# Decay exponents formed by GpSimd from broadcast rows, with the freed PSUM bank given to the small jobs

**Profile.** How to read it: one execution, slowest core, us unless ns; L and a number is a source line. 1 busy time by engine, 2 the same in 40 slices (tenths; PEclk the granted TensorE clock), 3 DMA queues, 4 the chain that set the end, 5 groups by cost and what they waited for, 6 DMA issues and landing times.

```text
span 1275.6 us, 26467 instructions
## 1 busy us (share of the span) xinstructions
PE 1143.8 (90%) x10320; PEld 891.6 (70%) x10320; DVE 1034.9 (81%) x1913; ACT 780.7 (61%) x1158; POOL 482.0 (38%) x551
## 2 busy tenths in 40 slices
PE   3689989998999899899989998999899889999996
PEld 2556767676776676667666766676667668899995
DVE  5888978897988898888988898889889854676565
ACT  3377567656766676666666666666666663454452
POOL 2032313521351226122613161316132626667765
PEclk9899999999999999999999999999999998999998
DMA  7000000100000000000100010001000031112211
GB/s 236 8 2 3 18 9 2 35 18 10 18 19 17 10 19 19 18 9 19 35 2 9 18 35 5 6 19 35 6 4 19 19 125 34 50 51 82 68 34 50
DMA packets 33051, 38.06 MB, mean 30 GB/s; under 512 B 2692, under 2 KB 31524, under 8 KB 32416
## 3 DMA queue, kind: packets, MB, share of 16 engines
q1 hardware_dynamic: 32496, 35.33, 9.1%
q0 software_dynamic: 432, 1.05, 0.5%
HBM read 28.24 MB, written 9.18 MB: 29 GB/s over the span
## 4 chain that ended last, share of the span: by engine, by line
PE 47%; ACT 21%; DVE 17%; issue 9%; POOL 2%; DMA 2%; SPq 1%; ACTq 0%; POOLq 0%; DVEq 0%
PE p_proj L913 17%; DVE bc L1659 7%; ACT bc L1259 6%; PE p_proj L269 6%; ACT bc L1250 5%; PE p_y L1033 4%; ACT L1259 3%; PE p_d L1003 3%; PE p_g L1017 3%; PE p_g L269 3%; PE p_t L1091 2%; DVE decay L1665 2%; PE p_t L913 2%; ACT decay L1288 2%; PE p_t L1054 1%
## 5 line engine op out<-in xcount | busy, mean ns | idle before, releaser
L1659 DVE SCALAR_TENSOR_TENSOR bc<-p_proj,cw,bc 128x510 f32<-128x510 f32 (+2 forms) x768 | 561.6, 740 | 120.1 <-ACT bc L1250 112.6
L1426 POOL TENSOR_SCALAR_AFFINE_SELECT decay<-decay 128x512 f32<-128x512 f32 x256 | 165.8, 649 | 624.1 <-ACT decay L1288 624.1
L1250 ACT ACTIVATE bc<-p_proj,cb,cw 128x512 f32<-128x512 f32 x256 | 198.4, 775 | 244.7 <-PE p_proj L913 244.7
L913 PE MATMUL p_proj<-xh_hi,w_hi 128*128 128x512 f32 x544 | 242.7, 446 | 22.2 <-DVE bc L1659 12.2
L913 PE MATMUL p_proj<-xh_hi,w_lo 128*128 128x512 f32 x544 | 216.9, 399 | 0.0
L913 PE MATMUL p_proj<-xh_lo,w_hi 128*128 128x512 f32 x544 | 216.1, 397 | 0.0
L1288 ACT ACTIVATE decay<-p_d 128x512 f32<-128x512 f32 x256 | 151.9, 593 | 68.8 <-PE p_d L1003 68.5
L1665 DVE TENSOR_TENSOR decay<-p_g,decay 128x512 f32<-128x512 f32 x256 | 174.2, 681 | 8.7 <-PE p_g L1017 8.5
L1017 PE MATMUL p_g<-bc 64*128 64x128 f32 x2048 | 151.5, 285 | 16.4 <-DVE decay L1665 15.9
L1017 PEld LDWEIGHTS p_g<-bc 64*128 64x128 f32 x2048 | 128.2, 188 | 52.8 <-issue 52.0
L913 PEld LDWEIGHTS p_proj<-xh_hi,w_hi 128*128 128x128 f32 x544 | 103.8, 191 | 67.7 <-DVE bc L1659 22.6
(11 more groups left out here) (174 smaller groups left out, 2089.9 us busy)
## 6 DMA issues: line engine op xcount, KB each, us to landing
bc<-w_tiles SPq DMA_DIRECT2D x4, 1088.0 KB, 12.0
x_in<-u SPq DMA_DIRECT2D x8, 512.0 KB, 3.9
z_raw<-u SPq DMA_DIRECT2D x8, 512.0 KB, 4.2
x_dram<-u_norm SPq DMA_DIRECT2D x8, 512.0 KB, 3.1
x_in<-x_dram SPq DMA_DIRECT2D x8, 512.0 KB, 3.9
bc<-x_dram SPq DMA_DIRECT2D x8, 512.0 KB, 4.8
out<-bc SPq DMA_DIRECT2D x7, 512.0 KB, 3.2
d_mov<-cs_dram SPq DMA_DIRECT2D x64, 12.0 KB
```

The lines of the kernel that those rows point to most:

```text
L913: r = nc.tensor.matmul(out, x, y, start=(k == 0 and m == 0), stop=(last and m == 2))
L1250: nc.scalar.activation(dst, p_proj[m % 2][:], ACT.Identity, bias=cb[:, m:m + 1], scale=cw[:, m, TAPS - 1:TAPS]).then_inc(s_tap3, 1)
L1426: pool.affine_select(out=v, in_=v, compare_op=ALU.is_ge, fill=0.0, base=0, pattern=[[0, NBC], [1, P]], channel_multiplier=-1).then_inc(s_m ...
L1659: nc.vector.scalar_tensor_tensor(out=d3[:, :, shift:], in0=src[:, :, :SEQ - shift], scalar=cw[:, m, w:w + 1], in1=d3[:, :, shift:], op0=AL ...
```

**Old kernel.**

- Time, median of 3 runs: 1276.24 us (1275.63 to 1279.05)
- Time of the profiled execution: 1277.37 us
- Its span: 1275.6 us
- PE busy: 1143.8 us (90%)
- DVE busy: 1034.9 us (81%)
- ACT busy: 780.7 us (61%)
- POOL busy: 482.0 us (38%)
- Mean granted TensorE clock: 0.983

**Computes.**

```python
def _segsum(x):
    T = x.shape[-1]
    cs = jnp.cumsum(x, axis=-1)
    ss = cs[..., :, None] - cs[..., None, :]
    mask = jnp.tril(jnp.ones((T, T), dtype=bool))
    return jnp.where(mask, ss, -jnp.inf)
...
A_cumsum = jnp.cumsum(A, axis=-1)
L = jnp.exp(_segsum(A))
Y_diag = jnp.einsum('bclhn,bcshn,bhcls,bcshp->bclhp', C, B, L, X)
...
Y_off = jnp.einsum('bclhn,bchpn,bhcl->bclhp', C, states, jnp.exp(A_cumsum))
```

**Patch.** The cumulative sums are no longer cut into three bfloat16 parts. They are stored as float32 in DRAM, and each pair of heads is read back as a row broadcast to 128 partitions, into a ring of three pieces (`cs_rows`). GpSimd subtracts a per-token column (`cs_tok`, from one more matmul in the `CSK` job) from the row, writes the exponent to the `decay` ring, and its causal selection now puts -1e30 into the exponent. ScalarE's exponential comes after that, from SBUF and in place, and VectorE's multiplication waits for it. The exponents of the state output (`e_off`) come from broadcast rows in SBUF as well, where a small TensorE job made them before. TensorE no longer has `decay_exponents` and `off_exponents`. The bank `p_d` becomes a third `p_t`, and a job opens when the job three before it has been read out.

```diff
+RING = 3
+PIECES = HEADS // 2
...
-        own = sb("own", [HEADS, XT * P], BF16)
-        cs_rest = y_half[0:HEADS, :]
-        cs_parts = sb("cs_parts", [HEADS, 3, TOK], BF16)
-        d_stat = sb("d_stat", [P, QUADS, TOK], BF16)
-        d_mov = sb("d_mov", [P, 2, QUAD, TOK], BF16)
+        cs_all = y_half[0:HEADS, :]
+        cs_rows = sb("cs_rows", [P, RING, 2, TOK])
+        cs_tok = sb("cs_tok", [P, 2, NBC, HEADS])
+        cs_off = sb("cs_off", [P, XT, 2 * P])
         mats_sb = sb("mats_sb", [P, 3 * P])
...
-        p_d, p_y = ps("p_d"), ps("p_y")
-        p_t = [ps("p_t0"), ps("p_t1")]
+        p_y = ps("p_y")
+        p_t = [ps("p_t0"), ps("p_t1"), ps("p_t2")]
...
@@ -689,7 +688,7 @@
 
         def bank(name, i):
             ahead = jobs_before(i)
-            return (ahead + place(name, i)) % 2
+            return (ahead + place(name, i)) % len(p_t)
 
         def jobs_of(i):
             return TAIL_JOBS if i == PAIRS else JOBS[i == 0]
...
 
-            k = place(name, i)
-            if k >= 2:
-                wait_taken(eng, jobs_of(i)[k - 2], i)
-            else:
-                eng.wait_ge(s_tdone["dve"], taken_before("dve", i) + (k - 1))
+            k = place(name, i) - len(p_t)
+            if k >= 0:
+                wait_taken(eng, jobs_of(i)[k], i)
+            elif i != 0:
+                wait_taken(eng, jobs_of(i - 1)[k], i - 1)
+            elif JOBS_AHEAD + k >= 0:
+                eng.wait_ge(s_tdone["dve"], JOBS_AHEAD + k + 1)
 
         def flat(t):
...
+        def exp_heads(n, i):
+
+            return exp_heads(0, i + 1) if n == SLOTS else last_heads(n, i) + early_heads(n, i)
+
...
+            def row_piece(i, k):
+
+                piece = i * PIECES + k
+                if piece >= RING:
+                    sp_.wait_ge(s_sub, 2 * (piece - RING + 1))
+                if k == 0:
+                    sp_.wait_ge(s_csst, i * 32 + 32)
+                heads = cs_dram[i % 2, 2 * k:2 * k + 2, :].rearrange("(o h) n -> o h n", o=1)
+                sp_.dma_start(cs_rows[:, piece % RING], heads.broadcast_to([P, 2, TOK])).then_inc(s_csrow[piece % RING], 16)
+
+            def off_rows(i):
+
+                if i != 0:
+                    sp_.wait_ge(s_eoff, i * 2)
+                for half in range(XT):
+                    for k in range(QUAD):
+                        rows = cs_dram[i % 2, half * HALF:(half + 1) * HALF, :].rearrange(
+                            "(s k o) (b c l) -> k c s o b l", k=QUAD, o=1, b=2, c=2)[k, 1]
+                        at = k * QPH * HDIM
+                        for b in range(2):
+                            sp_.dma_start(cs_off[at:at + QPH * HDIM, half, b * P:(b + 1) * P],
+                                          rows[:, :, b].broadcast_to([QPH, HDIM, P])).then_inc(s_csoff, 16)
+
...
-                sp_.wait_ge(s_parts, i * 3 + 3)
+                wait_taken(sp_, "CST", i)
                 sp_.sem_inc(s_held, 1)
...
-                sp_.dma_start(cs_dram.rearrange("a h n -> h a n"), cs_parts[:]).then_inc(s_csst, 16)
-                sp_.wait_ge(s_csst, i * 16 + 16)
-                sp_.sem_inc(s_held, 1)
...
+                    sp_.wait_ge(s_sub, (i - 1) * SLOTS)
+                for c in range(2):
+                    sp_.dma_start(cs_dram[i % 2, :, c * 2 * P:(c + 1) * 2 * P], cs_all[:, c * 2 * P:(c + 1) * 2 * P]).then_inc(s_csst, 16)
+                for k in range(PIECES):
+                    if k == RING:
+                        off_rows(i)
+                    if k == 9 and not first:
                         residual(i - 1, i)
...
+                    if k == 11 and not first:
                         store(i - 1)
+                    row_piece(i, k)
...
             def token_cumsums(i):
                 t = open_job("CSK", i)
                 for b in range(2):
-                    r = nc.tensor.matmul(t[:, b * HEADS:(b + 1) * HEADS], beyond, sp[:, 2 * b], start=True, stop=True)
-                r.then_inc(s_tfull, 1)
-
-            def off_exponents(i, half):
-
-                t = open_job(f"EC{half}", i)
-                pe.wait_ge(s_parts, i * 3 + 3)
-                if i == 0:
-                    pe.wait_ge(s_own, 16)
-                for part in range(3):
-                    cs = cs_parts[:, part].rearrange("p (b c l) -> p b c l", b=2, c=2)[:, :, 1]
-                    r = nc.tensor.matmul(t[:, 0:2 * P].rearrange("p (b l) -> p b l", b=2), own[:, half * P:(half + 1) * P], cs,
-                                         start=(part == 0), stop=(part == 2))
+                    nc.tensor.matmul(t[:, b * HEADS:(b + 1) * HEADS], beyond, sp[:, 2 * b], start=True, stop=True)
+                r = nc.tensor.matmul(t[:, 2 * HEADS:2 * HEADS + NBC * HEADS], upto, sp[:].rearrange("p c h -> p (c h)"),
+                                     start=True, stop=True)
                 r.then_inc(s_tfull, 1)
 
...
-            def decay_exponents(i, g):
-
-                q, k = g // QH, g % QH
-                if not (i == 0 and g == 0):
-                    pe.wait_ge(s_exp, i * SLOTS + g)
-                if k == 0:
-                    pe.wait_ge(s_dmov[q % 2], i * 64 + 32 * (q // 2 + 1))
-                    if q == 0:
-                        pe.wait_ge(s_dstat, i * 96 + 96)
-                    if q == QUADS - 1:
-                        pe.wait_ge(s_dstat3, i * 96 + 96)
-                rows = slice((k % 2) * NSTATE, (k % 2) * NSTATE + HPT)
-                for c in range(NBC):
-                    r = nc.tensor.matmul(p_d[:, c * P:(c + 1) * P], d_stat[rows, q, c * P:(c + 1) * P],
-                                         d_mov[rows, q % 2, k // 2, c * P:(c + 1) * P], start=True, stop=True)
-                r.then_inc(s_d, 1)
 
             def scores(i, g):
...
             def decays(i, g):
-                act.wait_ge(s_d, i * SLOTS + g + 1)
-                if not (i == 0 and g < NL):
-                    act.wait_ge(s_y, i * NQUAD + g // QUAD - 1)
-                nc.scalar.activation(decay[:, g % NL], p_d[:], ACT.Exp).then_inc(s_exp, 1)
+                act.wait_ge(s_mask, i * SLOTS + g + 1)
+                nc.scalar.activation(decay[:, g % NL], decay[:, g % NL], ACT.Exp).then_inc(s_exp, 1)
 
...
             def take_cs_beyond(i):
                 t = take("CSK", i)
+                if i >= 2:
+                    act.wait_ge(s_sub, (i - 1) * SLOTS)
+                nc.scalar.activation(cs_tok[:, i % 2].rearrange("p c h -> p (c h)"), t[:, 2 * HEADS:2 * HEADS + NBC * HEADS],
+                                     ACT.Copy).then_inc(s_cstok, 1)
                 if i != 0:
                     act.wait_ge(s_xdec, i * 4)
...
             def take_off(i, half):
-                t = take(f"EC{half}", i)
+                act.wait_ge(s_csoff, (i + 1) * 256)
                 if half:
                     wait_taken(act, "YO1", i)
                 elif i != 0:
                     wait_taken(act, "YO3-", i)
-                exp_out(e_off[:], t[:, 0:2 * P])
+                nc.scalar.activation(e_off[:], cs_off[:, half], ACT.Exp).then_inc(s_eoff, 1)
 
...
-            for e in range(2):
-                at = e * NSTATE
-                pool.dma_start(d_stat[at + CSL:at + HPT], marks).then_inc(s_pick, 16)
-                for half in range(2):
-                    pool.dma_start(d_mov[at:at + HPT, half], pick).then_inc(s_pick, 16)
             pool.wait_ge(s_init, 4)
 
-            def causal(i, g):
-
-                pool.wait_ge(s_exp, i * SLOTS + g + 1)
+            def decay_exponents(i, g):
+
+                if g % 2 == 0:
+                    piece = i * PIECES + g // 2
+                    pool.wait_ge(s_csrow[piece % RING], (piece // RING + 1) * 16)
+                if g == 0:
+                    pool.wait_ge(s_cstok, i + 1)
+                if not (i == 0 and g < NL):
+                    pool.wait_ge(s_y, i * NQUAD + g // QUAD - 1)
+                v = decay[:, g % NL].rearrange("p (c l) -> p c l", c=NBC)
+                row = cs_rows[:, (i * PIECES + g // 2) % RING, g % 2].rearrange("p (c l) -> p c l", c=NBC)
+                pool.tensor_tensor(v, row, cs_tok[:, i % 2, :, g].unsqueeze(2).broadcast_to([P, NBC, P]),
+                                   ALU.subtract).then_inc(s_sub, 1)
+                pool.wait_ge(s_sub, i * SLOTS + g + 1)
                 pool.sem_inc(s_held, 1)
-                v = decay[:, g % NL].rearrange("p (c l) -> p c l", c=NBC)
-                pool.affine_select(out=v, in_=v, compare_op=ALU.is_ge, fill=0.0, base=0,
+                pool.affine_select(out=v, in_=v, compare_op=ALU.is_ge, fill=-1e30, base=0,
                                    pattern=[[0, NBC], [1, P]], channel_multiplier=-1).then_inc(s_mask, 1)
+
+            def exponents_at(n, i):
+
+                now = [head for head in exp_heads(n, i) if head[1] % QH == 0]
+                soon = [head for head in exp_heads(n + 1, i) if head[1] % QH]
+                for head in now + soon:
+                    decay_exponents(*head)
 
```

(95 more changed lines are left out.)

**Estimate beforehand.** TensorE was taken as nearest to full, busy 122 of 133 us a pass. 107 us off it, less 42 us of added waits, less some 17 us for the next limit, gave about 48 us gained: 1228 us, range 1194 to 1270.

**After the run.** Change in run time: -1.1%.

The kernel after takes 1264.13 us (median of 4 runs, 1262.04 to 1265.57), beside 1277.15 us for the kernel before (4 runs, 1275.63 to 1279.05). The ratio is 0.9893, 95% interval 0.9881 to 0.9905: faster by 1.1%, 13 to 14 us. The prediction had the direction and a range of 76 us that holds the time near its upper end, but a gain of 48 us, more than three times the measured one.

The account below looks back on a forecast made before the run.

Parts of the forecast that it names:

- 107 us of decay matmuls: On TensorE: removing the p_d matmuls takes away 13.4 us a pass, 107 us in eight; a bound, not the gain.
- 17 us because VectorE and ScalarE limit the pass next: In the eight Mamba passes: some 17 us deducted from the gain because VectorE and the silus limit the pass next.
- The size of a pass: In the Mamba passes: a steady pass read as 133 us, with TensorE busy 122, VectorE 114 and ScalarE 91 us.
- the floor: In a Mamba pass: VectorE keeps about 112 us of work, so a pass could hardly fall below 120 us.
- GpSimd's latency: Ahead of ScalarE's exponential: GpSimd's subtraction and selection add waits of 42 us in eight passes.
- a wait of 1.3 us where each octet of heads begins: At the slot beginning an octet: GpSimd's work delays ScalarE's exponential and tap about 1.3 us, four times a pass.
- its case for the other side: Slots 11 to 14 and 24 to 29: bunched GpSimd work adds 128 us, about 1297 us; slower by over 0.3%: 0.17.
- GpSimd's price per operation: On GpSimd: a subtraction of 512 elements per head takes about 1.29 us, 41 us a pass.
- the third bank: In TensorE's small jobs: the third spare bank was expected to give little.

**Why the gain was a quarter of the forecast.**

**The main cause: most of TensorE's work was not what the pass waited for.** The prediction took 107 us of decay matmuls off TensorE, the busiest engine, and deducted only 17 us because VectorE and ScalarE limit the pass next, which leaves 90 us. With those matmuls alone taken out of the kernel before, and ScalarE's wait for them, the time fell from 1278.13 to 1253.61 us, 24.5 us or 1.9%. That term was mis-sized by more than three times, for two reasons.

The group's busy time was no measure of the engine's relief. TensorE's busy time fell by only 63 us (1143.8 to 1081.1) with it gone; in passes at a granted clock of 1.00 it fell by 8.7 us (114.29 to 105.57) where the group has 12.5 us, because pipelined matmuls overlap in such a sum.

And the pass used less than half of that. TensorE was busy 115.6 us of a pass of 124.9 us and VectorE 109.2 us, so the two were near each other from the start; with the matmuls gone the pass ended at 121.4 us, with VectorE busy 109.0 us and idle for 12.4 us. TensorE reaches VectorE through ScalarE: the projection is followed by ScalarE's newest convolution tap, and that by VectorE's three older ones. VectorE's waits for that tap can be sorted by what ScalarE did just before the tap. In the six steady passes of the kernel before they are 84 us together: 40 us (6.7 us a pass) with a ScalarE that had itself waited for the projection, and 44 us with a ScalarE that came straight from other work. With the decay matmuls gone the first kind shrank to 19 us (3.1 us a pass) and the second did not, at 48 us. TensorE had little more to give: its weight loads for the projection now waited for VectorE to free a bank, 23.0 us in 500 us of trace beside 7.2 us before. The longest of VectorE's waits for the tap is of the second kind, 3.51 us, and it is there with the decay matmuls and without them. This is ScalarE in that stretch of the kernel before (start, length, what, idle before):

```profile
782.53 1.05 ACT L1259 ACTIVATE bc<-bc 128x1024 f32<-128x1024 f32 x1
783.59 1.28 ACT L1278 ACT_TABLE_LOAD   x1
784.88 0.31 ACT L1278 ACTIVATE a_abs<-a_abs 128x128 f32<-128x128 f32 x1
785.21 1.28 ACT L1281 ACT_TABLE_LOAD   x1
786.51 0.31 ACT L1281 ACTIVATE a_abs<-a_abs 128x128 f32<-128x128 f32 x1
786.72 0.58 ACT L1291 ACTIVATE b_tok<-p_t 128x512 f32<-128x512 f32 x1
787.20 0.77 ACT L1250 ACTIVATE bc<-p_proj,cb,cw 128x512 f32<-128x512 f32 x1
```

ScalarE works without a gap there, through two table loads for the softplus, and VectorE waits until 788.01 us for the tap of the last line. The Trainium skill, in "ScalarE: Activation LUTs", section "What ACT_TABLE_LOAD costs", gives 1283 ns for a load and some 1380 ns of drain with it for every switch to another set. The trace agrees on the load (1.28 us) and shows no such drain on either side: the load starts as the activation ahead of it ends (782.53 + 1.05 us), and the next activation starts 1.29 us after the load does (783.59 to 784.88).

**The size of a pass was wrong, and with it the floor.** 133 us were taken as one pass, from a window that was not cut at passes. A pass is 124.9 us, and 100 us of decay matmuls, not 107, lie in eight. The prediction also held that a pass could hardly fall below 120 us, some 8 us over VectorE's work of 112 us. That is close to the 121.4 us measured without the matmuls, but by luck: with the right cut VectorE's work is 109.2 us before the change and 107.4 us after it, and the same 8 us on top would have put the floor at 115 to 117 us (an estimate from these numbers). What was too small is the allowance: VectorE's idle time without the matmuls is 12.4 us.

**GpSimd's latency costs about half of what was forecast.** With GpSimd's subtraction and selection left out of the kernel after, the time is 1241.69 us, 22.4 us under 1264.13, and this includes a selection that the kernel before has too. The prediction had 42 us, from a wait of 1.3 us where each octet of heads begins, 5.2 us a pass. ScalarE's waits were much longer than that, 18.8 us in a pass of the kernel after, and cost less, 22.4 us in eight passes. Three of them:

```profile
725.81 0.63 ACT L1244 ACTIVATE decay<-decay 128x512 f32<-128x512 f32 x1 [3.37 <-POOL decay L1390]
...
744.41 0.63 ACT L1244 ACTIVATE decay<-decay 128x512 f32<-128x512 f32 x1 [2.45 <-POOL decay L1390]
...
748.72 0.63 ACT L1244 ACTIVATE decay<-decay 128x512 f32<-128x512 f32 x1 [3.01 <-POOL decay L1390]
```

The first stands where an octet begins; 8.7 us of the 18.8 us lie from 744 to 755 us, behind GpSimd's norms, a place that the prediction named only in its case for the other side. In that pass ScalarE's waits for TensorE fell by 21.6 us (39.3 to 17.7), so most of the waiting for GpSimd lies where ScalarE had waited anyway. With ScalarE's order changed so that the tap goes first where an octet begins, its waits for GpSimd fell from 73.6 to 39.8 us in 500 us of trace and the time stayed at 1263.99 us, because ScalarE then waited for the projection instead. How the 22 us are spread over the slots was not settled. That the slots of the norms are sensitive is shown: two heads' work, 3.8 us a pass, put ahead of the norms made the kernel 28 us slower, at 1292.09 us. The loss of some 20 us that the prediction's other side put there did not come about in the kernel as changed.

**GpSimd's price per operation was too high, at little harm.** 1.29 us were estimated for the subtraction; it took 1.05 us. With the pause of 0.2 us ahead of the selection of 0.64 us, the two together still take the 1.9 us that the prediction set ahead of the exponential. GpSimd's larger work per pass (41.5 to 74.8 us) did not slow VectorE's operations: its taps take 740 ns in both traces and its product with the scores 681 ns.

**Two terms that were called little or not seen are each half of the net gain.** The prediction expected little from the third bank of the small jobs. With them back in two banks, the kernel after takes 1271.56 us: the third bank gives 7.4 us, though none of the waits it shortens stood out. And the start gained 6.7 us up to the first tap, which the prediction did not have: the kernel after no longer loads 1.05 MB of constants from GpSimd's queue while the weights come in. In three traces of kernels with those loads, ScalarE takes the third quarter of the weights at 24.5 to 25.2 us; in the five without them, at 18.4 to 19.2 us. No run took these loads away alone, so this is a reading of traces and not an isolated measurement. VectorE's shorter work, which the prediction gave no time of its own, gave 7.3 us when it was made alone in the kernel before.

The sum by the runs: 1278 us, less 24.5 us for the decay matmuls, less 11.9 us for everything else that the change takes away or gives (to 1241.69 us; 9.3 us of these lie before the middle of the first pass), plus 22.4 us for GpSimd's work per head, makes 1264.1 us. That the direction came out right owes something to luck: had GpSimd's part cost the 42 us of the forecast, the other measured parts (24.5 and 11.9 us) would not have covered it. The parts don't simply add up one by one: the seven passes from the first `z_silu` to the last take 849.2 us together with the matmuls alone removed and 849.4 us with GpSimd's part left out of the kernel after, although the latter also has the third bank and VectorE's shorter work. Why they end at the same length was not isolated. No run made ScalarE's other work shorter, so that it holds VectorE in the remaining waits is a reading of the traces.

**What to carry to other kernels.**

An engine that is busy 93% of a pass with another at 87% beside it is not a bottleneck whose relief can be counted in full, and a group's summed matmul time overstates what its removal frees. Take the work out of the old kernel alone, or bound it by the second engine's busy time plus those of its waits that do not lead straight back to the first. Here that could be read before the change: 6.7 us a pass of VectorE's waits, 54 us in eight passes, led straight back to TensorE, which is still twice what the removal gave, but not the 90 us of the forecast. Cut windows at an instruction that comes once a pass before dividing anything by passes. When an in-order engine waits at one place, removing the wait is worth time only if the next wait of that engine does not take it up, so compare the sum of its waits and not the one line.

**What the runs showed of the hardware.**

TensorE's granted clock fell within some passes, behind the gap that the softplus leaves, and not in others. Windows of the kernel with GpSimd's work left out:

```profile
core 0: us, PE busy (x) PEld busy (x) DVE busy (x) ACT busy (x) POOL busy (x), PEclk, DMA share, GB/s
390.00:393.00 3.00, 3.00 (x54) 2.38 (x54) 1.37 (x2) 2.95 (x4) 0.00 (x0) 1.00 0.00 0
393.00:396.00 3.00, 1.47 (x6) 0.87 (x6) 1.08 (x2) 2.97 (x5) 0.00 (x0) 1.00 0.00 0
396.00:399.00 3.00, 1.55 (x20) 1.43 (x21) 2.76 (x6) 2.87 (x6) 0.00 (x0) 0.58 0.02 5
399.00:402.00 3.00, 3.00 (x11) 2.13 (x10) 2.34 (x4) 0.00 (x0) 0.00 (x0) 0.50 0.03 9
402.00:405.00 3.00, 3.00 (x26) 2.23 (x25) 1.02 (x2) 1.30 (x2) 0.00 (x0) 0.78 0.36 126
405.00:408.00 3.00, 3.00 (x26) 2.26 (x26) 2.46 (x6) 1.59 (x4) 0.00 (x0) 1.00 0.17 61
```

TensorE was idle for 2.98 us ahead of 397.45 us, the granted clock was 0.5 of full speed (1.2 GHz of 2.4) from 399 to 402 us, and a projection matmul took 630 ns there where it takes 395 ns otherwise. The gap alone does not decide it: in a pass of the kernel after an idle gap of 2.98 us at the same place (ahead of 777.10 us) was followed by a granted clock of 1.00 throughout, and in a pass of the kernel before one of 2.15 us (ahead of 789.94 us) by 0.50 from 792 to 794 us. What makes the difference was not found. Passes of the kernel with GpSimd's work left out and a mean granted clock of 0.97 lasted 122.6 and 122.7 us, those with 0.99 lasted 121.1 to 121.6 us (the first pass apart). In the kernel after, one pass of 125.2 us had 0.97, and those with 0.99 or 1.00 took 122.5 to 124.1 us (the first apart). The mean granted clock of the profiled executions was 0.983 before, 0.976 after and 0.973 with the decay matmuls alone taken out, so the less busy TensorE lost a little of its speed with its work.
